# Mixture of experts: the router's matrix folded into the cells' matrix, and a new order of the pairs' work

## The diff under test

`rW1` is multiplied into `s2c_W` once, ahead of the MLP (`fold_router`, `take_turned`, `take_folded`), and `s2c_b @ rW1` is added to `rb1`. The cells' matmuls then give the router's rows on partitions 0 to 63 and the cells on 64 to 127; tanh reads the former from PSUM, and VectorE copies the latter to both halves in two operations. On TensorE, the spread of a pair's gates goes a pair ahead of its matmuls, the logits go ahead of the first pair, the whole decoding goes between the first two pairs, and the encoder's two halves go around the last pair. VectorE takes its shaping moments behind the third weighing and ends the choice of experts ahead of it. ScalarE normalises the decoded batch at the beginning of the next round and not at the end of its own; GpSimd inverts for the shaping norm behind the layer norm. In the MLP four banks' semaphores are replaced by a common pair, and one more bank holds the folding.

```diff
+    def fold_router(self, core, pe, ps):
+        HC, M = self.s2cW.shape[1:]
+        pe.wait_ge(*self.experts)
+        for m in range(HC):
+            mm = pe.transpose(ps[0:M, tile_of(core, m)], self.s2cW[:, m, :], core.ident[:])
+        mm.then_inc(self.folded, 1)
+        pe.wait_ge(self.folded, self.TAKEN)
+        for m in range(HC):
+            pe.matmul(ps[:, m * M:(m + 1) * M], self.s2cT[:, tile_of(core, m)], self.rW1[:], start=True, stop=True)
+        pe.matmul(ps[0:64, HC * M:HC * M + 1], self.rW1[:], self.s2cb[0:M], start=True, stop=True).then_inc(self.folded, 1)
+
+    def take_turned(self, v, ps):
+        v.wait_ge(self.folded, self.TURNED)
+        v.tensor_copy(self.s2cT, ps[0:self.s2cT.shape[0], 0:self.s2cT.shape[1]]).then_inc(self.folded, 1)
+
+    def take_folded(self, v, ps):
+        HC, M = self.s2rW.shape[1:]
+        v.wait_ge(self.folded, self.FOLDED)
+        v.tensor_tensor(self.rb1[:], ps[0:64, HC * M:HC * M + 1], self.rb1[:], ALU.add)
+        v.tensor_copy(self.s2rW.rearrange("p m k -> p (m k)"), ps[:, 0:HC * M]).then_inc(self.folded, 1)
...
 # mlp, TensorE and VectorE
+            W.fold_router(core, pe, folding)
             pe.wait_ge(scaled, 1)
...
             v.tensor_scalar(w1[:], w1[:], s2[:], None, ALU.mult).then_inc(scaled, 1)
+            W.take_turned(v, folding)
             power.squares_of(v, 1, Y[:, 2])
+            W.take_folded(v, folding)
             rms_norm(0)
...
 # experts, GpSimd
-                if shapes:
-                    shaped.invert(pool, i - 3, shaped.rstd)
-                    shaped.offset(pool, i - 3)
...
                         layer_norm(i + 2)
+                if shapes:
+                    shaped.invert(pool, i - 3, shaped.rstd)
+                    shaped.offset(pool, i - 3)
...
 # experts, ScalarE
             def body(i, p, a, b, c, more, joins, shapes, **_):
+                if a:
+                    FB.read(act, cont_use(i))
+                    act.activation(rT[0:64], FB.t[router], ACT.Tanh, bias=s2rb[:]).then_inc(heard, 1)
+                if shapes:
+                    decoded.wait(act, i - 3)
+                    normalise(i - 3, decoded.rstd, decoded.offsets, normed[1])
                 if c:
                     cells_to_spikes(c2s_use(i))
-                if a:
-                    FB.read(act, router_use(i))
-                    FB.emptied(act.activation(rT[0:64], FB.t[0:64], ACT.Tanh, bias=W.rb1[:]))
                 if joins:
                     normalise(i + 3, rstd, shift, normed[0])
+                if b:
+                    expert_hidden(hid_use(i, 0), 0)
                 if c:
-                    TP.read(act, decoded_use(i, a or b))
+                    TP.read(act, decoded_use(i, a, b))
...
-                if c:
-                    decoded.wait(act, i - 2)
-                    normalise(i - 2, decoded.rstd, decoded.offsets, normed[1])
...
 # experts, TensorE
                 for m in range(HC):
-                    for h in range(2):
-                        mm = pe.matmul(FB.t[h * M:(h + 1) * M], W.s2cW[:, m, :], enc[:, m, :], start=(m == 0),
+                    for to, w in ((router, s2rW), (cells_rows, W.s2cW)):
+                        mm = pe.matmul(FB.t[to], w[:, m, :], enc[:, m, :], start=(m == 0),
                                        stop=(m == HC - 1), skip_group_check=True)
...
             def body(i, p, a, b, c, more, **_):
                 if a:
                     cells(i)
+                if b:
+                    gates_T(i)
                 if c:
                     spikes(i)
...
                 if b:
-                    gates_T(i)
-                if a:
-                    FB.after(pe, cont_use(i))
-                    router(i, p)
-                if b:
                     GB.after(pe, gatesT_use(i))
                     spread_gates(i, 0)
-                if c:
-                    decode(i, decoded_use(i, a or b))
-                elif b or a:
-                    skip(TP, dec_use(i))
-                if b:
-                    expert_in(i, 0)
-                    spread_gates(i, 1)
                 if a:
                     logits(i)
                 if b:
+                    spread_gates(i, 1)
+                    expert_in(i, 0)
+                if c:
+                    decode(i, decoded_use(i, a, b))
+                elif a:
+                    TP.after(pe, logits_use(i))
+                    skip(TP, dec_use(i))
+                if b:
+                    spread_gates(i, 2)
                     expert_in(i, 1)
-                    spread_gates(i, 2)
                     expert_out(i, 0)
                 if more:
                     x_T(i + 1, next_xT_use(i))
...
                 if b:
+                    spread_gates(i, 3)
                     expert_in(i, 2)
-                    spread_gates(i, 3)
                     expert_out(i, 1)
+                if more:
+                    encoder(next_xT_use(i), next_enc_use(i), 0)
+                if b:
                     expert_in(i, 3)
+                if more:
+                    encoder(next_xT_use(i), next_enc_use(i), 1)
+                if b:
                     expert_out(i, 2)
-                if more:
-                    encoder(next_xT_use(i), next_enc_use(i))
-                if b:
                     expert_out(i, 3)
...
 # experts, VectorE
-                FB.emptied(v.tensor_scalar(contT[p][:], FB.t[:], W.s2cb[:], None, ALU.add))
+                v.tensor_scalar(contT[p][cells_rows], FB.t[cells_rows], W.s2cb[cells_rows], None, ALU.add)
+                FB.emptied(v.tensor_scalar(contT[p][0:M], FB.t[cells_rows], W.s2cb[cells_rows], None, ALU.add))
...
                     weigh(i, 0, 1 - p)
+                if a:
+                    tick.begin(i)
+                    take_logits(i)
+                if b:
+                    weigh(i, 1, 1 - p)
+                if a:
+                    TP.after(v, logits_use(i))
+                    choose(0)
...
+                if a:
+                    choose(1)
+                if b:
+                    weigh(i, 2, 1 - p)
                 if shapes:
                     v.wait_ge(summed[1], (i - 3) * 2 + 2)
                     shaped.moments_of(v, i - 3, Y[:, i - 2])
...
-                if b:
-                    weigh(i, 1, 1 - p)
-                if a:
-                    tick.begin(i)
-                    take_logits(i)
-                    TP.after(v, logits_use(i))
-                    choose(0)
-                if b:
-                    weigh(i, 2, 1 - p)
-                if a:
-                    choose(1)
                 if b:
                     weigh(i, 3, 1 - p)
                 if a:
                     gate(i)
```

More of the change, by code:

```diff
@@ L887, in __init__ @@
         cut = lambda at, n: self.table[:, at:at + n]
+        self.s2rW, self.s2cT = cut(0, HC * M).rearrange("p (m k) -> p m k", m=HC), cut(HC * M, HC * P)[0:M]
+        self.folded = core.sem("folded")
         at = E // 2 * P
@@ L967, in shape_biases @@
         assert step.n == self.SHAPED
+    TURNED, TAKEN, FOLDED, MERGED = range(1, 5)
+    def fold_router(self, core, pe, ps):
[16 more added lines that the diff above has]
+        v.tensor_copy(self.s2rW.rearrange("p m k -> p (m k)"), ps[:, 0:HC * M]).then_inc(self.folded, 1)
     def load(self, nc, eng, n):
@@ L1785, in mlp @@
         TP = Bank(core, ctx, "g_TP")
-        H = [Bank(core, ctx, f"g_H{k}") for k in range(FC)]
+        H = [ctx.enter_context(nc.psum_tensor(f"g_H{k}", [P, 512], F32)) for k in range(FC)]
+        folding = ctx.enter_context(nc.psum_tensor("g_fold", [P, 512], F32))
         OUT = [Bank(core, ctx, f"g_OUT{p}") for p in range(2)]
         scaled, yn_done, init = sem("scaled"), sem("yn_done"), sem("init")
+        h_full, h_free = sem("h_full"), sem("h_free")
         block = ctx.enter_context(nc.Block())
@@ L1811, in body @@
                 for m in range(FC):
-                    H[m].read(act, t + 1)
-                    H[m].emptied(act.activation(hid[p][:, m], H[m].t[:], ACT.Gelu, bias=b1[:, m:m + 1]))
+                    act.wait_ge(h_full, t * FC + (m + 1))
+                    act.activation(hid[p][:, m], H[m][:], ACT.Gelu, bias=b1[:, m:m + 1]).then_inc(h_free, 1)
             in_pairs(act, B, body)
@@ L1818, in _ @@
         def _(pe):
-            for bank in (TP, *H, *OUT):
+            for bank in (TP, *OUT):
                 bank.open(pe)
+            pe.sem_inc(h_free, FC)
+            W.fold_router(core, pe, folding)
             pe.wait_ge(scaled, 1)
@@ L1832, in body @@
                 for m in range(FC):
-                    H[m].fill(pe, t + 1)
-                    H[m].filled(pe.matmul(H[m].t[:], w1[:, tile_of(core, m)], ynT[p][:], start=True, stop=True))
+                    pe.wait_ge(h_free, t * FC + (m + 1))
+                    pe.matmul(H[m][:], w1[:, tile_of(core, m)], ynT[p][:], start=True, stop=True).then_inc(h_full, 1)
                 y_T(t + 1)
@@ L1842, in body @@
                         if c == 0:
```

(97 more changed lines are left out.)

## The computation

```python
B, S, D, H, M, E, K = (4, 256, 128, 256, 64, 8, 2)
...
spikes_enc = jax.nn.sigmoid(inputs_embeds @ enc_W + enc_b)
flat = spikes_enc.reshape(b * s, H)
cont = flat @ s2c_W + s2c_b
logits = jnp.tanh(cont @ rW1 + rb1) @ rW2 + rb2
probs = jax.nn.softmax(logits, axis=-1)
topw, topi = jax.lax.top_k(probs, K)
w = topw / topw.sum(-1, keepdims=True)
gates = (jax.nn.one_hot(topi, E, dtype=cont.dtype) * w[..., None]).sum(1)
h = jax.nn.relu(jnp.einsum('nm,emh->enh', cont, We1) + be1[:, None, :])
expert_out = jnp.einsum('enh,ehm->enm', h, We2) + be2[:, None, :]
output_flat = jnp.einsum('enm,ne->nm', expert_out, gates)
spikes_moe = jax.nn.sigmoid(output_flat @ c2s_W + c2s_b).reshape(b, s, H)
decoded = jax.nn.sigmoid(spikes_moe @ dec_W + dec_b)
return _layernorm(decoded, ln_g, ln_b)
```

## The kernel as it stood

| | |
|---|---|
| median of 3 runs | 1398.97 us (1394.0 to 1400.24) |
| profiled execution, its own time | 1402.63 us |
| its span in the trace | 1400.6 us |
| TensorE matmul busy, whole span | 1206.9 us (86%) |
| VectorE, ScalarE, GpSimd busy, whole span | 914.3, 915.1, 671.0 us |
| TensorE matmul busy, 1060 to 1100 us | 39.86 of 40 us, granted clock 1.00 |
| TensorE matmul busy, 1220 to 1260 us | 37.44 of 40 us, granted clock 1.00 |
| VectorE, ScalarE, GpSimd busy, 1220 to 1260 us | 25.56, 24.71, 22.23 us |

### Profiler output for the unedited kernel

The page is one execution under the profiler, slowest core; times in us unless marked ns, Lnnn a source line. Parts: engine busy times, 40 slices in busy tenths (PEclk is TensorE's granted clock), DMA queues, the critical chain, the costliest instruction groups (busy, mean ns, idle before and its releaser), DMA issues. The chain is left out here.

```text
span 1400.6 us, 27667 instructions
## 1 busy us (share of the span) xinstructions
PE 1206.9 (86%) x7434; PEld 531.7 (38%) x7434; DVE 914.3 (65%) x2917; ACT 915.1 (65%) x1373; POOL 671.0 (48%) x1127
## 2 busy tenths in 40 slices
PE   4688999999999999984999297999489999999983
PEld 1122222222222222222656296777234434343431
DVE  4477777777777777664899674665255666767552
ACT  2587999999999999975454661333335656566553
POOL 5444565555566656233455341222334555565444
PEclk9999999999999999996999698999689999999997
DMA  4665556555555555409700030000000000000000
GB/s 120 132 110 93 92 110 108 109 108 108 106 107 106 108 97 102 76 1 238 216 12 1 0 122 0 0 0 0 0 1 1 9 16 9 14 15 8 16 16 23
DMA packets 71178, 87.95 MB, mean 63 GB/s; under 512 B 10137, under 2 KB 64959, under 8 KB 65215
## 3 DMA queue, kind: packets, MB, share of 16 engines
q1 hardware_dynamic: 69078, 85.55, 29.1%
q10 hardware_dynamic: 2024, 1.51, 0.5%
HBM read 63.84 MB, written 31.59 MB: 68 GB/s over the span
## 5 line engine op out<-in xcount | busy, mean ns | idle before, releaser
L511 ACT ACTIVATE a_probs<-a_S 128x1024 f32<-128x1024 f32 x512 | 496.8, 1035 | 75.6 <-DVE a_S L653 68.3
L653 DVE TENSOR_TENSOR a_S<-a_S,a_tables 128x256 f32<-128x256 f32 (+1 forms) x512 | 281.6, 561 | 158.6 <-PE a_S L527 155.5
L534 PE MATMUL a_O<-a_probs,a_V 128*32 128x512 f32 x2048 | 276.5, 612 | 2.4 <-ACT a_probs L511 0.6
L527 PE MATMUL a_S<-a_Qs,a_Ks 48*128 48x512 bf16 x1024 | 180.6, 390 | 26.8 <-DMA a_Qs<-a_parts_dram 13.9
L527 PEld LDWEIGHTS a_S<-a_Qs,a_Ks 48*128 48x128 bf16 x1024 | 42.7, 93 | 243.2 <-ACT a_probs L511 194.7
L2057 ACT ACTIVATE e_hid<-e_H 128x512 f32<-128x512 f32 x128 | 69.5, 595 | 79.0 <-PE e_H L2162 79.0
L431 POOL CAST a_parts<-a_whole 128x512 bf16<-128x512 f32 x47 | 29.2, 620 | 157.7 <-DVE a_whole L663 148.8
L1813 ACT ACTIVATE g_hid<-g_H,w_b 128x512 f32<-128x512 f32 x64 | 44.0, 688 | 84.0 <-PE g_H L1834 84.0
L2160 PE MATMUL e_H<-e_gated,w_We 64*128 64x512 f32 x256 | 73.5, 651 | 11.9 <-DVE e_gated L2260 10.1
L2171 PE MATMUL e_O<-e_hid,w_We 128*64 128x512 f32 x256 | 72.5, 619 | 0.5 <-ACT e_hid L2057 0.5
L534 PEld LDWEIGHTS a_O<-a_probs,a_V 128*32 128x32 f32 x2048 | 40.4, 108 | 83.1 <-issue 68.0
(11 more groups left out here) (347 smaller groups left out, 2343.4 us busy)
## 6 DMA issues: line engine op xcount, KB each, us to landing
a_parts_dram<-a_parts SPq DMA_DIRECT2D x94, 192.0 KB, 5.6
a_Qs<-a_parts_dram SPq DMA_DIRECT2D x64, 192.0 KB
a_Qs<-a_parts_dram SPq DMA_DIRECT2D x64, 128.0 KB
m_taps_by_step<-h_taps SPq DMA_DIRECT2D x8, 1024.0 KB, 13.3
m_taps<-m_taps_by_step SPq DMA_DIRECT2D x8, 1024.0 KB, 5.0
a_Ks<-a_parts_dram SPq DMA_DIRECT2D x30, 192.0 KB
XY<-L_attn_x SPq DMA_DIRECT2D x16, 256.0 KB, 6.9
a_Qs<-a_parts_dram SPq DMA_DIRECT2D x64, 64.0 KB
```

The costliest lines, as they stand in the source:

```text
L511: act.activation(probs[n % KEPT][:], S[n % RING][:], ACT.Exp).then_inc(exped, 1)
L527: mm = pe.matmul(S[n % RING][:, par, :], Ks[p][rows, pr, kb * P:(kb + 1) * P], Qs[p][Q_OF(kb)][rows, pr, :], start=True, stop=True)
L534: mm = pe.matmul(O[VC * j:VC * (j + 1), :], V[q][:, kb, HG * g + j, :], probs[(2 * m + j // 2) % KEPT][:, j % 2, :], start=(kb == 0), stop ...
L653: v.tensor_tensor(s[:, :, where], s[:, :, where], wide, ALU.mult).then_inc(corrected, 1)
```

## Measured

The edit saved 1.3% of the run time.

The kernel after takes 1380.82 us (median of 4 runs, 1378.12 to 1381.71), the kernel before 1397.28 us beside it: a ratio of 0.987 (95% interval 0.9848 to 0.9891), 16.5 us faster. In a second comparison the same pair gave 1380.29 and 1398.92 us, a ratio of 0.9844 (0.9797 to 0.9891). The profiled execution of before took 1402.63 us, more than its median, so the two traces differ by more than the medians: 1400.6 against 1379.2 us, that is 21.4 us.

What follows compares the result with a forecast made beforehand. The prediction took TensorE to bound the experts' stage. Savings of 17.0, 10.1 and 1.7 us (together 28.8) against new costs of 4 and 1 us gave 1399 - 28.8 + 5 = 1375 us, range 1364 to 1388.

Steps and rivals of the forecast that it cites:

- The router's product disappears: 17.0 us: On TensorE in the experts' stage: the router's own matmul goes, saving 17.0 us over 16 batches.
- The wait for weighted cells, 10.1 us in ten rounds, should go: TensorE's wait for VectorE's weighted cells: moments placed behind the third weighing remove it, saving 10.1 us in ten rounds.
- In the first two rounds the router also waited 1.7 us: First two rounds: the router's 1.7 us wait for the cells' copy goes, since tanh reads the cells' bank directly.
- 0.3 us in each of 14 full rounds, 4 us: VectorE's two-step cells' copy delays the gates' cast and first spreading: 0.3 us in each of 14 full rounds, 4 us.
- The folding ahead of the MLP: Ahead of the MLP: a few small products while GpSimd inverts the norms, a cost of 1 us.

## Afterwards

### Why the prediction was right, and where its sum was not

The forecast was 1375 us in a range of 1364 to 1388, and 1380.82 us was measured: the side and the range held. The sum that led there did not.

**The main cause** of the 16.5 us is the new order of TensorE's work together with the later place of VectorE's shaping moments (the statistics of a decoded batch, which VectorE can take only when GpSimd has multiplied and added its gain and bias). With a product of the router's size put back into the kernel after, so that the time of the router on TensorE was back, it took 1386.04 us, still 17.1 us less than the kernel before on the same chip (1403.13). Before, VectorE took the moments behind a wait for GpSimd's two operations and ahead of the second weighing (the product of the cells with a pair's gates), and TensorE waited 1.56 us for the weighted cells. After, it takes them behind the third weighing, while TensorE has a pair and half of the encoder to do, and no wait is left there.

Both halves of this are needed. With the moments (and GpSimd's inversion for them) put back in the kernel after it took 1421.35 us, 41 us more than the kernel after beside it; with these moved alone in the kernel before it took 1405.21 us against 1398.92, because the wait only moved to the fourth pair (12.6 us in 13 rounds). The gain of the order lies mostly in the rounds with shaping: with the product put back, one of the eight middle rounds, which the kernel runs as a loop, takes 21.33 us where the kernel before took 22.45 (22.18 without one round at a low clock), and an early round without shaping 20.83 where it took 21.13. ScalarE's new order came with TensorE's in each of these runs, and its share was not measured apart.

**"The router's product disappears: 17.0 us" was the step that failed.** It was added as if TensorE's busy time were time of the round. With the folding alone, in the old order, the kernel took 1407.94 us against 1403.13: the product had run while VectorE cast the gates (turned them into the bf16 operand of the spreading, TensorE's product that lays a pair's gates over the partitions), and without it TensorE waited 12.8 us for that cast. The profile of before shows it in one round:

```profile
1183.77 1.07 PE L2132 MATMUL e_F<-e_contT,w_rW 64*64 64x512 f32 x2
...
1183.88 0.69 DVE L2254 CAST e_gatesT<-e_G 128x512 bf16<-128x512 f32 x1 [1.51 <-PE e_G L2146]
...
1184.77 0.39 PE L2152 MATMUL e_G<-e_gatesT,w_select 128*128 128x512 bf16 x1
```

The first spreading began 0.2 us after the cast ended, so 0.2 us is about all that the product held it up. In the profile of the folding alone the clock took the rest and more: its mean was 0.92 over 80 us in which each round had two waits, and five of the eight middle rounds ran at 0.93. With the gates transposed earlier as well, it took 1408.37 us; the wait moved on to the spikes' sigmoid (12.4 us). In the new order a product of that size put back cost 7 to 9 us in the profiles, and nothing that the medians tell apart (ratio to before 0.9872, against 0.987 and 0.9844 without it). As a balance of the traces the forecast's sum seems to hold, since TensorE is busy 20.1 us less in the stage and idle as long as before. But the idle time is as long only because new waits took the place of the old ones, 8.9 us for the cast among them, and the product put back in part only fills these. Taking it away gained nothing in the old order and less than half of the stage's 20 to 22 us in the new one.

**"The wait for weighted cells, 10.1 us in ten rounds, should go"** was right for the change, and the reason was half of it: the forecast credited the move of the moments, which alone gains nothing.

**"In the first two rounds the router also waited 1.7 us"** was right for the first: the second transposes stand 12.72 us behind the first ones, not 14.41. The second round gave a part or all of it back. TensorE reached the first spreading early and waited 3.9 us there, since VectorE still had a batch's moments and both copies to do ahead of the cast. Then the clock fell, as the windows of the kernel after show (length; busy time of TensorE, its weight loads, VectorE, ScalarE and GpSimd; granted clock; DMA):

```profile
1022.00:1028.00 6.00, 2.16 (x16) 0.98 (x16) 4.48 (x14) 2.68 (x6) 4.72 (x7) 1.00 0.00 1
1028.00:1034.00 6.00, 5.39 (x17) 2.76 (x17) 3.87 (x15) 0.43 (x1) 1.79 (x4) 0.56 0.00 0
1034.00:1040.00 6.00, 5.28 (x17) 1.74 (x16) 0.99 (x4) 1.79 (x5) 0.00 (x0) 0.59 0.00 0
```

TensorE was granted its full 2.4 GHz ahead of the wait and, for most of 11 us behind it, 1.2 GHz. Its timeline has the same four matmuls at both levels:

```profile
1028.61 0.54 PE L2189 MATMUL e_G<-e_gatesT,w_select 128*128 128x512 bf16 x1 [3.90 <-DVE e_gatesT L2294]
...
1031.03 2.08 PE L2197 MATMUL e_H<-e_gated,w_We 64*128 64x512 f32 x4
...
1040.05 1.13 PE L2197 MATMUL e_H<-e_gated,w_We 64*128 64x512 f32 x4
```

How long the clock then stayed low differs between two traces of the same kernel. In the second one, behind a like wait, the last two windows are:

```profile
1028.00:1034.00 6.00, 4.84 (x16) 2.80 (x17) 3.85 (x14) 0.22 (x1) 1.87 (x4) 0.50 0.00 0
1034.00:1040.00 6.00, 5.28 (x25) 1.88 (x26) 2.73 (x10) 2.99 (x7) 1.51 (x2) 0.93 0.00 0
```

The second round took 20.46 us there and 22.38 in the first trace, against 20.03 in the kernel before. The forecast saw neither the wait nor the clock. The Trainium skill's page "TensorE: Matmul & The Clock Gate" (Part 1, "What's actually happening") says that the throttled clock is the default state and that activity releases it; the trace agrees: the clock is 0.56 and 0.59 behind the wait, and with TensorE at work again it comes back, so that the four matmuls at 1040.05 us take 1.13 us.

**"0.3 us in each of 14 full rounds, 4 us"** for the doubled copy was well sized for the waits of those rounds (5.0 us in 14), and missed the second round and a second wait, 5.4 us of the spikes' matmuls for the copy of the experts' sum. With the cast put ahead of both copies the kernel took 1374.4 us (ratio 0.9797 to before). By the traces that is 4 to 6 us of the stage; since the cast then also goes ahead of the one copy of before, the doubling cost at most that.

**The folding ahead of the MLP** was given 1 us and cost none that is seen: the stage's first transposes begin 0.9 us earlier than before. A cost of 1 us could hide there, since traces of kernels with the folding put these transposes anywhere from 1002.58 to 1005.23 us.

That the forecast came out near is in part luck, because its errors offset each other: too much for the product, too little for the new waits, and nothing for the drain (the last rounds, without a new batch to encode), where 3.5 us came from the end of the stage. How these 3.5 us divide between the folding and ScalarE's new place for the normalisation was not tried; nor was the whole new order with the router's own product and its chain in place.

### What to carry to other kernels

An instruction on the busiest engine is worth its length only where nothing else was being waited for at that place; see in the timeline what would hold the next instruction if it were gone. When work is moved off a wait on one engine, it needs a stretch of the other engine's work of at least its own length to hide in, so the two orders have to be changed together: here the later moments alone made the kernel 0.3% slower, the rest of the change without them 1.4% slower, and both together made it 1.3% faster. Short waits can cost more than they last: in the folding alone, waits of 1.10 and 1.49 us in one round were followed by four matmuls of 1.80 us in place of 1.13, though three of its eight middle rounds kept the full clock.

### What the runs showed of the hardware

VectorE's small steps were stretched beside GpSimd's additions. Timeline of both engines in the kernel after, one round:

```profile
1199.59 0.19 DVE L2309 SCALAR_TENSOR_TENSOR e_cand<-e_hit,w_table 128x32 f32<-128x32 f32 x1
1199.63 1.29 POOL L2022 TENSOR_TENSOR XY<-XY,w_bias 128x512 f32 x1 [0.19 <-POOL XY L2019]
...
1199.82 0.19 DVE L2310 TENSOR_REDUCE e_first<-e_cand 128x4 f32<-128x32 f32 x1
...
1200.04 0.93 DVE L2311 TENSOR_TENSOR e_mask<-e_cand,e_first 128x32 f32<-128x32 f32 x1
1200.88 2.49 POOL L2013 TENSOR_TENSOR XY<-XY  x2
1201.00 1.19 DVE L2313 SCALAR_TENSOR_TENSOR e_logit<-e_mask,e_logit 128x32 f32<-128x32 f32 x1
```

A step on 128x32 values takes 0.19 us alone. The two with two inputs in SBUF that began well inside an addition took 0.93 and 1.19 us and ended about when that addition did (1200.97 and 1200.92 us; 1202.19 and, at half of the pair, 1202.13 us). The reduction between them (L2310), with one input, began inside an addition as well and took its 0.19 us. The Trainium skill's page "SBUF — State Buffer" (section "Who interferes with whom") says that a VectorE instruction with two SBUF inputs contends with a GpSimd instruction that reads SBUF, and that the port pair they share is an exclusive lock; the trace agrees with both. The new order put the choice of experts beside these additions, and the mean of the last of these steps (L2313) rose from 252 to 691 ns. It may be part of why a round in the loop takes 20.92 us and one without shaping 20.19; no run shows how much.

A copy of 64 partitions by 512 values out of PSUM took 757 ns, one of 128 partitions had taken 751: VectorE gave nothing back for half the partitions, so the copy split by partitions cost twice (12.1 and 12.1 us in 16 rounds, against 12.0). ScalarE's tanh and VectorE's first copy read different partitions of the same bank at the same time, in the first round from 1014.44 to 1015.02 us. Neither took longer for it: the tanh took 682 ns and had taken 683 in the kernel before, and the second copy, begun behind the tanh, took 755 ns against 757.
